# Last layer and last norm by sequence, its scale in the weights, and less work in VectorE's queue

### What is the reference?

```python
def _layernorm(x, axis=-1, eps=1e-05):
    m = jnp.mean(x, axis=axis, keepdims=True)
    v = jnp.var(x, axis=axis, keepdims=True)
    return (x - m) / jnp.sqrt(v + eps)
...
# _L0_attn_ref: causal softmax attention
# _L0_xattn_ref: softmax cross-attention, masked, its weights multiplied by fside
# _L0_ffn_ref: a dense layer and 8 low-rank experts, two of them chosen by token
# _L1_attn_ref: a memory of 40 taps along the tokens, between two dense layers
# _L1_xattn_ref: retention with a decay and a gate
    def _L1_ffn_ref(x, w1_w, w1_s, w2_w, w2_s, h1_w, h1_s, h2_w, h2_s, w3_w, w3_s):
...
        def _tlin(x, w, s):
            return jnp.einsum('bsi,oi->bso', x, w) * s
...
        h = jax.nn.silu(_tlin(x, w1_w, w1_s)) * _tlin(x, w2_w, w2_s)
        h = jax.nn.gelu(_tlin(h, h1_w, h1_s), approximate=False)
        h = jax.nn.gelu(_tlin(h, h2_w, h2_s), approximate=False)
        return _tlin(h, w3_w, w3_s)
```

### What does the change do?

- The output layer of the last block and its addition and statistics go by sequence (ffY.0 to ffY.7) instead of by pair. Its scale s3, which VectorE multiplied onto the result, is multiplied once onto the weights, on GpSimd (scaleO).
- For sequences 6 and 7 the root of the last norm is ScalarE's (dev), then VectorE takes the reciprocal and normalises (fin), and each is stored by itself; the pairs 0 to 2 go as before.
- VectorE writes the first keys of a sequence, copied for four heads, in one operation instead of four.
- VectorE's copy of the router's product is left out: the experts' weights multiply it where the matmul left it. The sum of spectra goes from VectorE to GpSimd (spec), and the copies of the retention's values from VectorE to ScalarE (projV.2).
- All five order lists are new. Among other things ScalarE takes seven weight copies instead of five, and VectorE the applies 1.2, 2.2, 3.3, 4.2, 5.1, 5.2 instead of 4.0, 2.3, 3.3, 4.2, 5.0, 5.2, 5.3.

```diff
-        "firstK.0 firstQ.0 firstK.1 M.0.0 M.0.1 M.0.2 M.0.3 S.0 projV.0.0 M.1.0 projV.0.1 T.0.0 projK.0.1 M.1.1 "
+        "firstQ.0 firstK.0 firstK.1 M.0.0 M.0.1 M.0.2 M.0.3 S.0 projV.0.0 projV.0.1 projK.0.1 M.1.0 firstK.2 T.0.0 "
...
-        "ff.3.1.0 ff.3.1.1 ff.2.2.1 ff.3.2.0 ff.3.2.1 ffY.2 ffY.3"
+        "ff.2.1.1 xT.4.3 ff.1.2.1 ff.3.0.0 ff.3.0.1 ff.3.0.2 ff.3.0.3 ff.2.2.0 ffY.2 ff.3.1.0 ff.3.1.1 ff.2.2.1 ffY.3 "
+        "ff.3.2.0 ff.3.2.1 ffY.4 ffY.5 ffY.6 ffY.7"
...
     "ACT": (
...
+        "ff.3.1.1 ff.2.2.1 ff.3.2.0 ff.3.2.1 dev.6 dev.7"
...
     "DVE": (
-        "firstK.0 max.0.0 max.0.1 max.0.2 projV.0.0 projV.0.1 copy.0.0 max.0.3 firstK.2 max.1.0 copy.0.1 max.1.1 "
+        "firstK.0 max.0.0 max.0.1 max.0.2 max.0.3 projV.0.0 projV.0.1 firstK.2 copy.0.0 copy.0.1 max.1.0 max.1.1 "
...
-        "ff.2.0.3 rg.3 rstd.5.0 retY.3 rstd.4.3 ff.3.0.0 ff.3.0.1 apply.5.0 ff.3.0.2 ffY.1 rstd.5.1 ff.3.0.3 ffY.2 "
-        "rstd.5.2 ffY.3 rstd.5.3 apply.5.2 apply.5.3"
+        "retY.3 rstd.4.3 ff.3.0.0 ff.3.0.1 ff.3.0.2 ff.3.0.3 ffY.2 ffY.3 rstd.5.0 rstd.5.1 apply.5.1 ffY.4 ffY.5 "
+        "ffY.6 rstd.5.2 ffY.7 apply.5.2 fin.6 fin.7"
...
     "POOL": (
...
+        "rstd.3.0 apply.3.0 bd.1.3 recip.12 rstd.2.1 bd.2.0 apply.2.1 recip.13 rstd.0.3 vpad.13 apply.0.3 xb.2.1 "
+        "xb.0.2 scaleO xb.0.3 rstd.1.2 vpad.14 vpad.15 spec.1 rstd.3.1 xb.1.2 apply.3.1 xb.3.0 square.0 rstd.2.2 cs.0 "
...
     "SP": (
-        "wh apply.5.0 apply.5.1 apply.5.2 apply.5.3"
+        "wh apply.5.0 apply.5.1 apply.5.2 fin.6 fin.7"
...
@@ -464,7 +469,7 @@
                 return out_taken, arg[0] + 1
             if kind == "rT":
                 return rTs_ready, SOFT_NO[arg[0]] + 1
-            if kind in ("y", "experts", "memY", "retY"):
+            if kind in ("y", "experts", "memY", "retY", "ffY"):
                 return z_ready, z_counts[op]
             if kind == "xT":
                 return xTs_ready, xT_no(*arg) + 1
@@ -474,9 +479,8 @@
                 return (k4_cos, k4_sin)[k], arg[0] + 1
             if kind == "projQ4":
                 return (q4_cos, q4_sin)[k], arg[0] + 1
-            one = dict(projQ1=statT_ready[1], route=routed, gatedT=gatedT_ready, projP=p_ready,
-                       silu=silu_ready, spread=spread_ready, rgT=rg_ready, freqW=wfreq_ready, foldV=wvc_ready, dft=prod_ready, idft=mem_ready,
-                       ffY=y_free)[kind]
+            one = dict(projQ1=statT_ready[1], route=gated_ready, gatedT=gatedT_ready, projP=p_ready,
+                       silu=silu_ready, spread=spread_ready, rgT=rg_ready, freqW=wfreq_ready, foldV=wvc_ready, dft=prod_ready, idft=mem_ready)[kind]
             return one, (arg[0] if arg else 0) + 1
 
         @block.sync
@@ -511,11 +515,15 @@
                     for half_no in range(2):
                         sp.wait_ge(first_keys[half_no], FIRST // 2)
                     load("wh")
+                elif op[0] == "fin":
+                    b = op[1]
+                    sp.wait_ge(last_ready, b - B + 3)
+                    sp.dma_start(t["out"][:, b:b + 1, :], X[:, b:b + 1, :]).then_inc(out_done, 16)
                 else:
                     _, n, j = op
                     sp.wait_ge(*normed(n, j))
                     sp.dma_start(t["out"][:, 2 * j:2 * j + 2, :], X[:, 2 * j:2 * j + 2, :]).then_inc(out_done, 16)
-            sp.wait_ge(out_done, 16 * PAIRS)
+            sp.wait_ge(out_done, 16 * (PAIRS + 1))
 
         @block.gpsimd
         def _(pool):
@@ -585,6 +594,16 @@
                         pool.wait_ge(*normed(n, j))
                     bias = ("bo0", "bo1", "base_b", "bias2", "out_b")[n + 1]
                     pool.tensor_tensor(Z[:, 2 * j:2 * j + 2, :], X[:, 2 * j:2 * j + 2, :], bcast(row(bias), 2), ALU.add).then_inc(xb_ready, 1)
+                elif kind == "spec":
+                    j, = arg
+                    pool.wait_ge(prod_ready, j + 1)
+                    if j >= 2:
+                        wait_misc(pool, ("idft", j - 2))
+                    pool.tensor_tensor(spec[:, j % 2, :, :], prod[:, :, 0, :], prod[:, :, 1, :], ALU.add).then_inc(spec_ready, 1)
+                elif kind == "scaleO":
+                    pool.wait_ge(ld["wo3"], 16)
+                    pool.wait_ge(ld["rows"], 16)
+                    pool.tensor_tensor(wo3[:, :, :], wo3[:, :, :], bcast(row("s3"), KT), ALU.mult).then_inc(wo3_scaled, 1)
                 elif kind == "masks":
                     pool.wait_ge(ld["maskI"], 16)
                     pool.tensor_scalar(maskHi[:, :, :], maskI[:, :, :], -1.0, MASK_HI, ALU.add, ALU.mult)
@@ -732,11 +751,22 @@
                         act.activation(gateA[:, m % 2, :], bank[:, 0:2 * S], ACT.Tanh, scale=halves[:, 1 + m:2 + m]).then_inc(gateA_ready, 1)
                     else:
                         if j >= 2 and m == 0:
-                            wait_misc(act, ("ff", j - 2, 2, 1) if layer == 1 else ("ffY", j - 2))
+                            for free in [("ff", j - 2, 2, 1)] if layer == 1 else [("ffY", b) for b in (2 * j - 4, 2 * j - 3)]:
+                                wait_misc(act, free)
                         for half in range(2):
                             last = act.activation(hid[layer][:, j % 2, 2 * m + half, :], bank[:, 2 * S * half:2 * S * (half + 1)],
                                                   ACT.Gelu, scale=col("sh1" if layer == 1 else "sh2", 2 * m + half))
                         last.then_inc(hid_ready[layer], 1)
+
+                elif kind == "projV":
+                    c, h = arg
+                    bank = ready(op)
+                    act.copy(vals[:, c, 4 * h:4 * h + 4, :], bank.rearrange("p (b d) -> p b d", b=4)).then_inc(vals_ready[c], 1)
+                elif kind == "dev":
+                    b, = arg
+                    act.wait_ge(eps_ready, 1)
+                    act.wait_ge(stats_ready, z_adds.index(("ffY", b)) + 1)
+                    act.activation(dev[:, b % 2:b % 2 + 1], mv[:, 0, b, 1:2], ACT.Sqrt, bias=eps1[:, :]).then_inc(dev_ready, 1)
 
         @block.vector
         def _(dve):
@@ -819,20 +849,15 @@
                 elif kind == "firstK":
                     b, = arg
                     bank = ready(op)
-                    for i in range(HG):
-                        last = dve.tensor_scalar(bd[:, b, i, :], bank[:, 0:S], col("bk0"), col("head", i), ALU.add, ALU.mult)
-                    last.then_inc(first_keys[0], 1)
+                    heads = inner(cols[:, COLS["head"]:COLS["head"] + HG], S)
+                    dve.scalar_tensor_tensor(bd[:, b, :, :], bcast(bank[:, 0:S], HG), col("bk0"), heads,
+                                             ALU.add, ALU.mult).then_inc(first_keys[0], 1)
                 elif kind == "projV":
                     c, h = arg
                     bank = ready(op)
-                    src = bank.rearrange("p (b d) -> p b d", b=4)
-                    dst = vals[:, c, 4 * h:4 * h + 4, :]
-                    if c == RET:
-                        ins = dve.tensor_copy(dst, src)
-                    else:
-                        dve.wait_ge(ld["rows"], 16)
-                        ins = dve.tensor_tensor(dst, src, bcast(row("bv0" if c == 0 else "bv1"), 4), ALU.add)
-                    ins.then_inc(vals_ready[c], 1)
+                    dve.wait_ge(ld["rows"], 16)
+                    dve.tensor_tensor(vals[:, c, 4 * h:4 * h + 4, :], bank.rearrange("p (b d) -> p b d", b=4),
+                                      bcast(row("bv0" if c == 0 else "bv1"), 4), ALU.add).then_inc(vals_ready[c], 1)
                 elif kind == "projK4":
                     h, = arg
                     dst = statT[:, 2, 512 * h:512 * (h + 1)].rearrange("p (b s) -> p b s", b=4)
@@ -882,15 +907,14 @@
                     bank = ready(op)
                     dve.wait_ge(ld["rbr"], 16)
                     both = bank[:, 0:2 * (128 + E_)].rearrange("p (e n) -> p e n", e=2)
-                    dve.tensor_tensor(lg[:, :, :], both[:, :, 128:], bcast(rbr[:, :], 2), ALU.add)
-                    dve.tensor_copy(axs[:, :, :, :].rearrange("p a b c -> p a (b c)"), both[:, :, 0:128]).then_inc(routed, 1)
-                    dve.wait_ge(routed, j + 1)
+                    link(dve.tensor_tensor(lg[:, :, :], both[:, :, 128:], bcast(rbr[:, :], 2), ALU.add))
                     dve.max(top[:, 0, :], lg[:, 0, :])
                     link(dve.max(top[:, 1, :], lg[:, 1, :]))
                     dve.tensor_tensor(lsub[:, :, :], lg[:, :, :], inner(top[:, :, 0], E_), ALU.subtract).then_inc(lsub_ready, 1)
                     dve.tensor_tensor(keep[:, :, :], lg[:, :, :], inner(top[:, :, 1], E_), ALU.is_ge).then_inc(keep_ready, 1)
                 elif kind == "gate":
                     j, = arg
+                    bank = ready(("route", j))
                     dve.wait_ge(keep_ready, j + 1)
                     dve.wait_ge(lexp_ready, j + 1)
                     link(dve.tensor_tensor(kept[:, :, :], keep[:, :, :], lexp[:, :, :], ALU.mult))
@@ -900,7 +924,8 @@
```

(59 more changed lines are left out.)

### Where does the old version spend its time?

One profiled execution on the slowest core, in us unless ns is written; L12 is line 12 of the kernel. 1 busy time (PEld: TensorE's weight loads), 2 busy tenths in 40 slices (PEclk: granted clock), 3 DMA queues, 4 the chain that ended last, 5 costly groups with the idle time before them and its releaser, 6 DMA issues. The chain is left out here.

```text
span 262.7 us, 6350 instructions
## 1 busy us (share of the span) xinstructions
PE 246.6 (94%) x2085; PEld 180.7 (69%) x2085; DVE 194.4 (74%) x540; ACT 154.5 (59%) x656; POOL 90.2 (34%) x190
## 2 busy tenths in 40 slices
PE   8899999999999999999979999898899999999990
PEld 4566565656666777755656867557589888898890
DVE  3789989999999999999999887785837362170015
ACT  5799888999989997823778324112365441311320
POOL 0266313325301853533735232447551303020002
PEclk9999999999999999999999999999999999999998
DMA  6992062000000000000000000000000000000001
GB/s 176 347 322 103 4 230 94 1 2 1 4 0 2 4 0 4 0 4 0 2 1 2 2 0 0 4 1 4 0 2 0 2 0 0 0 24 20 0 0 40
DMA packets 4381, 9.22 MB, mean 35 GB/s; under 512 B 727, under 2 KB 2814, under 8 KB 4222
## 3 DMA queue, kind: packets, MB, share of 16 engines
q1 hardware_dynamic: 4350, 8.83, 9.7%
HBM read 8.30 MB, written 0.52 MB: 34 GB/s over the span
## 5 line engine op out<-in xcount | busy, mean ns | idle before, releaser
L633 ACT ACTIVATE probs<-ps,nmax 128x128 f32<-128x128 f32 x256 | 90.6, 390 | 6.0 <-DVE nmax L759 5.2
L633 ACT ACTIVATION_READ_ACCUMULATOR probs<-ps,nmax 128x1 f32 x256 | 58.7, 229 | 0.0
L1263 PE MATMUL ps<-hid,wh 128*128 128x256 f32 x256 | 57.0, 380 | 0.1
L1263 PEld LDWEIGHTS ps<-hid,wh 128*128 128x128 f32 x256 | 48.0, 190 | 6.5 <-DVE hid L989 0.3
L570 POOL TENSOR_TENSOR rstd<-vpe,mhalf 128x2 f32<-128x2 f32 x24 | 16.7, 698 | 100.6 <-DVE vpe L879 100.6
L759 DVE TENSOR_REDUCE nmax<-ps 128x4 f32<-128x512 f32 x64 | 41.8, 680 | 4.8 <-PE ps L1049 4.4
L1058 PE MATMUL ps<-ident,probs 128*128 128x128 f32 x256 | 36.7, 276 | 1.6 <-DMA ident<-in_ident 0.8
L1058 PEld LDWEIGHTS ps<-ident,probs 128*128 128x128 f32 x256 | 29.1, 141 | 9.2 <-DVE weightsT L771 2.0
L737 ACT ACTIVATE hid<-ps,cols 128x256 f32<-128x256 f32 x32 | 13.3, 472 | 32.6 <-PE ps L1263 32.4
L1049 PE MATMUL ps<-bd,statT 32*128 32x512 f32 x192 | 27.4, 639 | 0.2 <-DVE weightsT L781 0.2
L1068 PE MATMUL ps<-weightsT,vpad 128*32 128x128 f32 x768 | 25.3, 275 | 0.7 <-issue 0.6
(11 more groups left out here) (153 smaller groups left out, 405.3 us busy)
## 6 DMA issues: line engine op xcount, KB each, us to landing
wh<-in_wh SPq DMA_DIRECT2D x1, 2048.0 KB, 7.7
rows<-in_rows SPq DMA_DIRECT2D x1, 576.0 KB, 6.1
X<-in_X SPq DMA_DIRECT2D x1, 512.0 KB, 6.6
ctxT<-in_ctxT SPq DMA_DIRECT2D x1, 512.0 KB, 7.5
wh<-in_maskI SPq DMA_DIRECT2D x1, 512.0 KB, 8.2
gT<-in_gT SPq DMA_DIRECT2D x1, 512.0 KB, 8.3
wi<-in_wi SPq DMA_DIRECT2D x1, 512.0 KB, 6.6
out<-X SPq DMA_DIRECT2D x4, 128.0 KB, 1.9
```

The source lines that it names most:

```text
L633: last = act.activation(p, scores_ps(n, i)[:, S * h:S * (h + 1)], ACT.Exp, bias=nmax[:, u % (2 * GROUPS), h:h + 1], accum_out=rowsum[:, n ...
L1263: last = pe.matmul(bank[:, 2 * S * half:2 * S * (half + 1)], wh[:, layer - 1, c, o:o + 128], hid[layer - 1][:, j % 2, c, :], start=(c == 0 ...
```

### How long did it take before?

| | |
|---|---|
| median of three runs | 264.51 us (264.14 to 264.69) |
| the profiled execution | 264.52 us, span in the profile 262.7 us |
| TensorE matmul busy | 246.6 us, 94%, 2085 instructions |
| VectorE busy | 194.4 us, 74%, 540 instructions |
| ScalarE busy | 154.5 us, 59%, 656 instructions |
| GpSimd busy | 90.2 us, 34%, 190 instructions |
| granted TensorE clock | 0.996 |

### Did it help?

The edit hardly moved the run time (-0.39%).

| | before | after |
|---|---|---|
| median, 8 runs each | 264.62 us (264.07 to 265.01) | 263.65 us (262.67 to 263.93) |
| ratio, 95% interval | | 0.9961 (0.9949 to 0.9973) |
| the profiled execution's span | 262.7 us | 261.9 us |
| VectorE busy | 194.4 us, 540 instructions | 189.2 us, 524 instructions |
| ScalarE busy | 154.5 us | 158.8 us |

The change gains 1.0 us. VectorE's busy time fell by 5.2 us, and yet the last matmul ends 0.3 us later than before: what the profile shows of a gain lies behind it.

A forecast was written before the change was run, and what follows sets the result against it. VectorE was taken to set the pace from about 20 to 160 us, TensorE to be busy without a gap from 200 us. 264.5 - 3.0 (less VectorE work) - 0.4 (the end) = 261.1 us, range 258.4 to 264.3.

The forecast's parts named there:

- the end: Behind the last matmul: last row about 3.2 us behind instead of 3.6, and a smaller last store; 0.4 us gained.
- VectorE's relief: Before 165 us: operations merged, dropped or moved off VectorE, net about 5.4 us less work for it.
- 3 us kept: Middle: of about 5.4 us less VectorE work, 3 us stays as gain; chains, slower GpSimd sums and TensorE absorb part.
- The two pairs of normalisations: Before 165 us: two applies come to VectorE early, about 0.6 us each, estimated from the pair at the end.
- four normalisations in a queue: At the end: VectorE must still normalise four sequences and take two reciprocals, so the last row comes about 3.2 us behind.
- The named way to a slower time: Middle: TensorE really limits, GpSimd sums lengthen the memory layer's chain, hand-overs wait; about 265.3 us; chance of slower 0.13.

### Why was the prediction right in direction and wrong in size?

**What decided the outcome.** The forecast was 3.4 us, of which 3.0 from less VectorE work in the middle and 0.4 from the end; 1.0 us was measured. With only the end changed and the scaling of the output weights put where it disturbs nobody, the kernel took 262.97 us, ratio 0.9940 to before (0.9918 to 0.9961); the whole change has 0.9961. So the end carries the gain, and all the rest together, VectorE's relief and the new lists, adds nothing to it that can be measured. Inside the rest two amounts cancel: the relief is worth about 3 us in the new lists, and the lists cost about as much.

**The failed step: "3 us kept" of 5.4 us less VectorE work.** VectorE was busy 38.8 of 40 us between 80 and 120 us, and the prediction read that as the limit, so that work taken from VectorE would come back as time; it has no term for what the relief and the new lists cost. VectorE is not the limit alone:

- With first keys in one operation and the retention's value copies on ScalarE, about 2.6 us less on VectorE in the old order, the kernel took 265.11 us against 264.68 us (ratio 1.0015). The copy then stood in ScalarE's queue ahead of a copy that TensorE waits for, 0.66 us instead of 0.23.
- With 6.9 us of TensorE work left out (32 mask matmuls), and no other, it gained 1.2 us. TensorE, VectorE and ScalarE hand each other units of work through a few buffers and were 98, 94 and 92% busy between 40 and 80 us of the kernel before. In these two runs the work taken from one of them came back mostly as waiting.

**What the sum left out: the price of the relief.** Each part was priced at the VectorE time that it frees.

- Leaving out the router's copy keeps an accumulator bank until the experts' weights are ready. In the old order the full relief took 277.03 us, 12.7 us slower, and with that copy back 267.01: about 10 us for a copy of 0.42 us, four times. TensorE's waits on the last reader were 7 us, and the granted clock fell to 0.79 and 0.64 behind one of them and to 0.50 behind another.
- The sum of spectra costs GpSimd 1.27 us instead of VectorE's 0.70, and TensorE waited 2.1 us for it in the old order. It also stops VectorE: beside one such sum two normalisations took 1.55 us instead of 0.60, 0.95 us lost where 0.70 was moved.
- The two pairs of normalisations that came to VectorE early were priced at 0.6 us each. They took 1.55 and 1.58 us, both beside GpSimd's `tensor_tensor`, and TensorE waited 0.91 us for the second.
- The new lists hide most of these prices, but are not free. In them the relief is worth about 3 us (266.26 us with it put back on VectorE, 263.65 us as changed), as forecast; with it put back that kernel is about 2 us slower than before although it has the better end. An estimate from these runs: 1.2 us from the end and 2.6 us from the relief, less 1.0 us measured, leave a little under 3 us that the lists cost. How much of the price is inherent in an order made for the relief, and how much lies in where the put-back operations stood, was not separated.

**The end was mis-sized.** The forecast had the last row 3.2 us behind the last matmul instead of 3.6 and 0.4 us gained. It came at 2.7 us with 0.2 us off the store: 5.95 us from last matmul to end became 4.8, 1.15 us. The mechanism was right: one sequence's addition and statistics (0.83 us) instead of a pair's (256.93 to 258.66) stand behind the last matmul, and GpSimd's power is gone from the chain. The prediction counted four normalisations in a queue, but two of them, 0.60 us from 257.99 on, ran mostly while ScalarE loaded its table for the root (257.13 to 258.41). The load itself, 1.28 us on the chain, was not in the prediction; even with it the end came out better than forecast.

**The scaling of the weights was priced at nothing.** It is one operation of 1.27 us on GpSimd that nothing waits for. With the last layer alone changed and the scaling placed in the middle, the kernel took 264.67 us, no gain: VectorE's comparison of 16 elements took 1.32 us beside it, 0.16 before, and the last matmul came 1.3 us later. Moved to where VectorE's operations read an accumulator bank and kept their length (0.42 us), the same kernel took 262.97. In the changed kernel it stood beside such operations too and held up none.

**The named way to a slower time** was TensorE as the real limit with hand-overs lengthened, 265.3 us. The kernel got faster, so it did not come. Its longer hand-overs were real in the old order (2.1 us of waits for the sums on GpSimd), its premise was not: taking 6.9 us of TensorE work away gained 1.2 us.

### What carries over to other kernels?

Three engines at 92 to 98% each, joined by a few buffers, had no single limit here: test with work left out of one engine before counting on relief for it. Price a move by what it holds and delays (a bank, the receiver's queue, the other engine's access to memory), not only by the time it frees. Put GpSimd's long operations on on-chip memory beside VectorE's operations that read an accumulator bank. The gain that held here was behind the last matmul: split the last unit, and take slow steps out of its chain.

### What did the runs show of the hardware?

- GpSimd's `tensor_tensor` on on-chip memory held up some of VectorE's operations for as long as it ran: a 128x16 comparison with both inputs in on-chip memory took 1.32 us instead of 0.16 beside a 1.28 us scaling, two 128x128 normalisations 1.55 us instead of 0.60 beside a 1.30 us sum. Operations that read an accumulator bank kept their length beside the same scaling: 0.42 us each at 197 us; and in the changed kernel three of 128x512, the last of them beside the scaling, took 1.88 us, as they did elsewhere in it. The Trainium skill, SBUF — State Buffer, section "Who interferes with whom", states it as an exclusive lock on a port pair that VectorE and GpSimd share, taken by a VectorE instruction with two on-chip inputs or in a two-port mode. By that rule VectorE waits the other instruction out, and both traces agree: its operations ended 0.03 and 0.09 us behind GpSimd's. In which mode the normalisation ran, the traces do not show.
- TensorE's granted clock was 1.00 in the stretch in which it was busy 0.71 of 3 us, then 0.79 and 0.64 in the two stretches behind it, a mixture of the levels 2.4 and 1.2 GHz, and 1.00 again from 79 us. Behind another wait of 2.65 us it was 0.50, the lower level, from 140 to 143 us. Of the value products 32 instructions took 1.79 us at 76.64 us, 1.08 us in the kernel before.
- The load of ScalarE's table for the root did not start early, though ScalarE had been idle for 2.75 us: it began at 257.13, once the statistics were there, took 1.28 us, and the root followed 0.02 us later. It is on the chain that ended last. Another load for a root in the same kernel did start right behind the operation before it (at 187.29 us, its root 4.2 us behind the load's end); why the two differ is not shown. The Trainium skill, ScalarE: Activation LUTs, section "What ACT_TABLE_LOAD costs", gives 1.28 us for the load and 1.38 us for a drain, about 2.7 us for every switch. The trace agrees on the load; no drain of that length lies between load and root, and the measurement decides.
